# A cumulative sum in attention: VectorE scan over reversed keys in place of transposes and triangular matmuls

## The diff under test

The context is also stored with the tokens of each sequence in reversed order, and the first attention's keys and values come from that copy. With reversed keys the sum over the keys behind a key is a running sum from the left. The exponential is taken in the tile itself, without a transpose, in rows of 4 heads x 129 elements. The first element of each head stays at zero. A VectorE scan, state = keep x state + e, runs over the 516 elements, and `keep` is zero at each head's first element so that the sum starts anew. Elements 0 to 127 of a head are then the exclusive sums, and element 128 the total. On TensorE the transpose and the four matmuls with the triangular matrix of each unit go away. On VectorE the product with the distance (reading PSUM) and the small product of the reciprocal with the squared gamma go away and the scan comes in. On GpSimd a product of the sums with a table of distance times squared gamma comes in, with a table that is built once per program. The masks and the distance are written for reversed keys. The other three stages are not touched.

```diff
         later = sb("later", [P, P])
-        tri = sb("tri", [P, P])
         padmask = sb("padmask", [P, P])
...
         dist = sb("dist", [P, P])
+        distg = sb("distg", [P, 4, 4 * P])
+        keep = sb("keep", [P, 4 * (P + 1)])
         half16 = sb("half16", [P, 2])
...
         m2 = sb("m2", [P, 2, 4])
-        sm0 = sb("sm0", [P, 2, 4 * P])
-        e0 = sb("e0", [P, 2, 4 * P])
+        e0 = sb("e0", [P, 2, 4, P + 1])
         rz = sb("rz", [P, 2, 4])
...
-        scores, turned, sums, attn_out = bank("scores"), bank("turned"), bank("sums"), bank("attn_out")
+        scores, turned, values, attn_out = bank("scores"), bank("turned"), bank("values"), bank("attn_out")
         ffn = bank("ffn")
...
         scored, maxed, taken = sig("scored", UA), sig("maxed", UA), sig("taken", UA)
-        less1, turned1, exp1 = sig("less1", UA), sig("turned1", UA), sig("exp1", UA)
-        summed, recip1, distanced = sig("summed", UA), sig("recip1", 2 * UA), sig("distanced", UA)
+        less1, exp1, cumulated = sig("less1", UA), sig("exp1", UA), sig("cumulated", UA)
+        distg_ready, recip1, distanced = sig("distg_ready", 0), sig("recip1", UA), sig("distanced", UA)
         normed = sig("normed", UA)
...
             (wk0[:], a["wk0"]), (wv0[:], a["wv0"]), (bk0[:], a["bk0"]), (bv_r[:], rows(a["bv0"], D)),
-            (gam[:], rows(a["gammas"], H0)), (half16[:], a["half16"]), (tri[:], a["tri"]), (later[:], a["later"]),
+            (gam[:], rows(a["gammas"], H0)), (half16[:], a["half16"]), (later[:], a["later"]),
             (ident[:], a["ident"]), (dist[:], a["dist"]),
...
             cT_d = a["cT"].rearrange("(c q) t -> q c t", q=P)
+            cR_d = a["cR"].rearrange("(c q) t -> q c t", q=P)
             x_d = a["x"]
...
                 eng.dma_start(xT[:], xT_d[:, :, bass.ts(p, T2)]).then_inc(a_loaded.sem, 16)
-                eng.dma_start(cT[:], cT_d[:, :, bass.ts(p, T2)]).then_inc(a_loaded.sem, 16)
+                eng.dma_start(cT[:], cR_d[:, :, bass.ts(p, T2)]).then_inc(a_loaded.sem, 16)
...
             V.memset(v0[:], 1.0)
+            V.memset(e0[:], 0.0)
+            V.memset(keep[:].rearrange("q (n k) -> q n k", n=4)[:, :, 1:P + 1], 1.0)
+            V.memset(keep[:].rearrange("q (n k) -> q n k", n=4)[:, :, 0], 0.0)
             V.memset(v1[:], 1.0)
...
             pool.wait_ge(set_up.sem, SETUP_A)
+            for j in range(4):
+                V.tensor_tensor(distg[:, j, :].rearrange("q (c e k) -> q c e k", c=2, e=2),
+                                dist[:].unsqueeze(1).unsqueeze(1).broadcast_to([P, 2, 2, P]),
+                                gam2[:].rearrange("q (c j e) -> q j c e", c=2, j=4)[:, j, :, :].unsqueeze(3)
+                                .broadcast_to([P, 2, 2, P]), ALU.mult).then_inc(distg_ready.sem, 1)
+            pool.wait_ge(distg_ready.sem, 4)
...
-                V.tensor_tensor(out_.rearrange("q (n k) -> q n k", n=4), in_.rearrange("q (n k) -> q n k", n=4),
-                                m.unsqueeze(2).broadcast_to([P, 4, P]), ALU.subtract).then_inc(done.sem, 1)
+                V.tensor_tensor(out_, in_, m.unsqueeze(2).broadcast_to([P, 4, P]), ALU.subtract).then_inc(done.sem, 1)
+
+            def heads(ap):
+                return ap.rearrange("q (n k) -> q n k", n=4)
...
                 if pos % 2 == 1 and 0 <= u < UA:
+                    d = heads(dec0[:, u % 2, :])
+                    pool.wait_ge(cumulated.sem, cumulated.at(p, u + 1))
+                    pool.wait_ge(turned2.sem, turned2.at(p, u - 1))
+                    V.tensor_tensor(d, e0[:, u % 2, :, 0:P], heads(distg[:, u % 4, :]), ALU.mult).then_inc(distanced.sem, 1)
                     pool.wait_ge(distanced.sem, distanced.at(p, u + 1))
-                    d = dec0[:, u % 2, :].rearrange("q (n k) -> q n k", n=4)
+                    pool.wait_ge(recip1.sem, recip1.at(p, u + 1))
                     V.tensor_tensor(d, d, rz[:, u % 2, :].unsqueeze(2).broadcast_to([P, 4, P]),
...
                     pool.wait_ge(maxed.sem, maxed.at(p, s + 1))
-                    pool.wait_ge(turned1.sem, turned1.at(p, s - 1))
-                    less(sm0[:, s % 2, :], sc0[:, s % 4, :], m1[:, s % 2, :], less1)
+                    pool.wait_ge(normed.sem, normed.at(p, s - 1))
+                    less(e0[:, s % 2, :, 1:P + 1], heads(sc0[:, s % 4, :]), m1[:, s % 2, :], less1)
                 u = s - 2
...
                     pool.wait_ge(maxed2.sem, maxed2.at(p, u + 1))
-                    less(dec0[:, u % 2, :], dec0[:, u % 2, :], m2[:, u % 2, :], less2)
+                    less(heads(dec0[:, u % 2, :]), heads(dec0[:, u % 2, :]), m2[:, u % 2, :], less2)
...
                     pool.wait_ge(maxed3.sem, maxed3.at(p, v + 1))
-                    less(sc3[:, 0, :], sc3[:, 0, :], m3[:, v % 2, :], less3)
+                    less(heads(sc3[:, 0, :]), heads(sc3[:, 0, :]), m3[:, v % 2, :], less3)
...
                 if pos % 2 == 1 and s < UA:
-                    act.wait_ge(turned1.sem, turned1.at(p, s + 1))
-                    act.wait_ge(summed.sem, summed.at(p, s - 1))
-                    S.activation(e0[:, s % 2, :], turned[:], ACT.Exp).then_inc(exp1.sem, 1)
+                    act.wait_ge(less1.sem, less1.at(p, s + 1))
+                    S.activation(e0[:, s % 2, :, 1:P + 1], e0[:, s % 2, :, 1:P + 1], ACT.Exp).then_inc(exp1.sem, 1)
...
                     dve.wait_ge(v_proj.sem, v_proj.at(p, 1))
-                    V.tensor_tensor(v0[:, :, :, 0:DH0], sums[:].rearrange("q (b n d) -> q b n d", b=PAIR, d=DH0),
+                    V.tensor_tensor(v0[:, :, :, 0:DH0], values[:].rearrange("q (b n d) -> q b n d", b=PAIR, d=DH0),
                                     bv_r[:].rearrange("q (n d) -> q n d", d=DH0).unsqueeze(1).broadcast_to([P, PAIR, H0, DH0]),
...
                 u = s - 1
-                if pos % 2 == 1 and 0 <= u < UA:
-                    dve.wait_ge(summed.sem, summed.at(p, u + 1))
+                if pos % 2 == 0 and 0 <= u < UA:
+                    dve.wait_ge(exp1.sem, exp1.at(p, u + 1))
+                    e = e0[:, u % 2, :, :].rearrange("q n k -> q (n k)")
+                    V.tensor_tensor_scan(e, keep[:], e, 0.0, ALU.mult, ALU.add).then_inc(cumulated.sem, 1)
+                    dve.wait_ge(cumulated.sem, cumulated.at(p, u + 1))
                     dve.wait_ge(normed.sem, normed.at(p, u - 1))
-                    dve.wait_ge(turned2.sem, turned2.at(p, u - 1))
-                    V.reciprocal(rz[:, u % 2, :], heads(sums[:])[:, :, P - 1]).then_inc(recip1.sem, 1)
-                    dve.wait_ge(recip1.sem, recip1.at(p, 2 * u + 1))
-                    rzu = rz[:, u % 2, :].rearrange("q (c e) -> q c e", c=2)
-                    V.tensor_tensor(rzu, rzu, gam2[:].rearrange("q (c j e) -> q j c e", c=2, j=4)[:, u % 4, :, :],
-                                    ALU.mult).then_inc(recip1.sem, 1)
-                    V.scalar_tensor_tensor(heads(dec0[:, u % 2, :]), heads(sums[:]), 0.0,
-                                           dist[:].unsqueeze(1).broadcast_to([P, 4, P]),
-                                           ALU.max, ALU.mult).then_inc(distanced.sem, 1)
+                    V.reciprocal(rz[:, u % 2, :], e0[:, u % 2, :, P]).then_inc(recip1.sem, 1)
...
                     score_unit(0, p)
-                    pe.wait_ge(distanced.sem, distanced.at(p, 0))
-                    project_tokens(sums, tokens([cT]), [wv0]).then_inc(v_proj.sem, 1)
+                    pe.wait_ge(v_ready.sem, v_ready.at(p, 0))
+                    project_tokens(values, tokens([cT]), [wv0]).then_inc(v_proj.sem, 1)
                 elif pos % 2 == 0 and pos // 2 < UA:
...
                 s = pos // 2
-                if pos % 2 == 1 and s < UA:
-                    pe.wait_ge(less1.sem, less1.at(p, s + 1))
-                    pe.wait_ge(exp1.sem, exp1.at(p, s))
-                    pe.wait_ge(exp2.sem, exp2.at(p, max(s - 2, 0)))
-                    turn_heads(turned, sm0[:, s % 2, :]).then_inc(turned1.sem, 1)
                 u = s - 3
                 if pos % 2 == 0 and 0 <= u < UA:
-                    pe.wait_ge(exp1.sem, exp1.at(p, min(u + 3, UA)))
+                    pe.wait_ge(exp2.sem, exp2.at(p, u))
                     pe.wait_ge(less2.sem, less2.at(p, u + 1))
...
                     pe.wait_ge(exp2.sem, exp2.at(p, u + 1))
+                    if u == 0:
+                        pe.wait_ge(v_ready.sem, v_ready.at(p, 1))
                     if j == 0:
...
                     last.then_inc(weighed.sem, 1)
-
-            def attention_sums(pos, p):
-                u = pos // 2 - 1
-                if pos % 2 == 0 and 0 <= u < UA:
-                    pe.wait_ge(exp1.sem, exp1.at(p, u + 1))
-                    if u == 0:
-                        pe.wait_ge(v_ready.sem, v_ready.at(p, 1))
-                    pe.wait_ge(distanced.sem, distanced.at(p, u))
-                    for n_ in range(4):
```

(16 more changed lines are left out.)

## What the kernel has to compute

```python
scores = einsum('bhqd,bhkd->bhqk', q, k) / sqrt(dk)
p = softmax(where(allow, scores, NEG))            # causal
p = p * allow
distcum = cumsum(p, axis=-1)
disttotal = sum(p, axis=-1, keepdims=True)
position_effect = abs(idx[:, None] - idx[None, :])
dist_scores = sqrt(clip((disttotal - distcum) * position_effect, 0.0, None))
gamma = -softplus(gammas)
total_effect = clip(exp(dist_scores * gamma), 1e-5, 1e5)
attn = softmax(where(allow, scores * total_effect, NEG))
out = einsum('bhqk,bhkd->bhqd', attn, v)
...  # output projection, layer norm, feed-forward, layer norm
...  # second layer: a Mamba2 block, then cross attention over the context
```

## Where the time went without the edit

| what | value |
|---|---|
| time, median of 3 runs | 1862.47 us (1859.13 to 1866.93) |
| span of the profiled execution | 1852.8 us |
| TensorE busy, matmuls | 1682.0 us (91%), 10184 instructions |
| TensorE busy, weight loads | 1484.4 us (80%) |
| VectorE busy | 1337.4 us (72%), 2591 instructions |
| ScalarE busy | 893.9 us (48%) |
| GpSimd busy | 723.3 us (39%), 571 instructions |
| chain that ended last, by engine | PE 61%, DVE 15%, issue 13%, POOL 9%, ACT 2% |
| of it, triangular matmuls (L1125) | 6% |
| of it, both transposes of the first attention (L1061, turned) | 6% |
| of it, VectorE's convolution taps (L872) | 3% |

### Its profile

One profiled execution on the slowest core, in us unless ns is written; L12 is line 12 of the kernel. 1 busy time (PEld: TensorE's weight loads), 2 busy tenths in 40 slices (PEclk: granted clock), 3 DMA queues, 4 the chain that ended last, 5 costly groups with the idle time before them and its releaser, 6 DMA issues.

```text
span 1852.8 us, 29246 instructions
## 1 busy us (share of the span) xinstructions
PE 1682.0 (91%) x10184; PEld 1484.4 (80%) x10184; DVE 1337.4 (72%) x2591; ACT 893.9 (48%) x1829; POOL 723.3 (39%) x571
## 2 busy tenths in 40 slices
PE   5878999999999999999999999999999999988785
PEld 4777787978889797978879797888979797876674
DVE  2755868778786877878687877878687786766542
ACT  2334546454464655455464645446465545544421
POOL 2334444534253453535253453425344353432010
PEclk7688889898998989898998989899898989888765
DMA  5000000000000000000000000000000000000000
GB/s 185 1 18 1 24 1 24 1 30 1 29 0 21 7 0 28 0 28 0 28 1 1 27 0 28 0 28 0 23 6 0 28 0 18 1 12 1 12 6 6
DMA packets 25530, 28.93 MB, mean 16 GB/s; under 512 B 3975, under 2 KB 21767, under 8 KB 25223
## 3 DMA queue, kind: packets, MB, share of 16 engines
q1 hardware_dynamic: 25478, 28.26, 4.8%
HBM read 24.05 MB, written 4.19 MB: 15 GB/s over the span
## 4 chain that ended last, share of the span: by engine, by line
PE 61%; DVE 15%; issue 13%; POOL 9%; ACT 2%; DVEq 0%; SPq 0%; POOLq 0%
PE mamba L1028 8%; PE ffn L1155 7%; PE scores L1068 6%; PE turned L1061 6%; PE cross L1028 6%; PE sums L1125 6%; PE ffn L1028 4%; PE attn_out L1113 3%; POOL dec L381 3%; POOL dec L389 3%; PE cross L1272 3%; DVE acc L872 3%; PE cross L1068 3%; PE sums L1028 3%; DVE dec L773 2%
## 5 line engine op out<-in xcount | busy, mean ns | idle before, releaser
L381 POOL TENSOR_TENSOR sm<-sc,m 128x512 f32<-128x512 f32 x128 | 149.3, 1167 | 575.8 <-DVE m L787 549.8
L389 POOL TENSOR_TENSOR dec<-dec,rz 128x512 f32<-128x512 f32 x128 | 176.0, 1375 | 164.5 <-DVE dec L773 164.5
L515 ACT ACTIVATE e<-turned 128x512 f32<-128x512 f32 x128 | 76.0, 593 | 288.5 <-PE turned L1061 288.4
L381 POOL TENSOR_TENSOR dec<-dec,m 128x512 f32<-128x512 f32 x128 | 144.0, 1125 | 84.8 <-DVE m L797 84.8
L1125 PE MATMUL sums<-tri,e 128*128 128x128 f32 x1024 | 175.7, 328 | 0.1
L1068 PE MATMUL scores<-k,q 32*128 32x128 f32 x1024 | 167.5, 309 | 1.0 <-DVE k L753 1.0
L381 POOL TENSOR_TENSOR sc<-sc,m 128x512 f32<-128x512 f32 x64 | 69.1, 1080 | 253.9 <-DVE m L949 253.9
L1125 PEld LDWEIGHTS sums<-tri,e 128*128 128x128 f32 x1024 | 165.6, 244 | 2.6 <-issue 1.5
L1068 PEld LDWEIGHTS scores<-k,q 32*128 32x128 f32 x1024 | 140.2, 208 | 16.1 <-issue 8.9
L1113 PEld LDWEIGHTS attn_out<-v,e 128*128 128x128 f32 x1024 | 141.0, 213 | 5.7 <-ACT e L511 4.5
L1113 PE MATMUL attn_out<-v,e 128*128 128x17 f32 x1024 | 139.5, 270 | 4.2 <-ACT e L511 4.2
(11 more groups left out here) (205 smaller groups left out, 4232.9 us busy)
## 6 DMA issues: line engine op xcount, KB each, us to landing
xT<-in_xT SPq DMA_DIRECT2D x16, 256.0 KB, 2.7
cT<-in_cT SPq DMA_DIRECT2D x16, 256.0 KB, 3.0
xin<-in_x SPq DMA_DIRECT2D x16, 256.0 KB, 3.4
cTc<-in_cT SPq DMA_DIRECT2D x16, 256.0 KB, 2.7
out<-co SPq DMA_DIRECT2D x16, 256.0 KB, 2.2
win<-in_win SPq DMA_DIRECT2D x1, 1288.0 KB
w<-in_w SPq DMA_DIRECT2D x1, 1024.0 KB
wk<-in_wk SPq DMA_DIRECT2D x2, 256.0 KB, 3.7
```

The costliest lines, as they stand in the source:

```text
L381: V.tensor_tensor(out_.rearrange("q (n k) -> q n k", n=4), in_.rearrange("q (n k) -> q n k", n=4), m.unsqueeze(2).broadcast_to([P, 4, P]), ...
L389: V.tensor_tensor(d, d, rz[:, u % 2, :].unsqueeze(2).broadcast_to([P, 4, P]), ALU.mult).then_inc(normed.sem, 1)
```

## Expected

TensorE was taken to bound the steady part, except a third of each pass through VectorE's taps. From 1862 us, 167 came off, 67 returned as discount and 5 for tables: about 1767, stated 1765 us, 8 in 10 between 1695 and 1825.

## Timing with the edit

The edit cost 10.0% of the run time.

The kernel after takes 2046.94 us (median of 4 runs, 2041.68 to 2048.41), against 1864.4 us before. The ratio is 1.100, with a 95% interval of 1.0958 to 1.1043: a loss of 183 us, where a gain of about 100 was forecast.

A forecast was written before the change was run, and what follows sets the result against it.

The forecast's parts named there:

- its sum: Whole kernel: 1862 - 167 + 67 + 5, about 1767 us, stated as 1765 us.
- the discount of two fifths: Taken off the 167 us for VectorE's fixed order and third of the pass, and TensorE's lower clock: 67 us.
- its sentence on the other side: GpSimd's work in one position, VectorE stalled before its scan, clock near 0.80: near 1875 us; slower by over 0.5%: 0.07.
- GpSimd's slack: GpSimd's added product: 1.2 us each, 150 us in all; its 39% becomes some 50%, with slack in most positions.
- some 9%, 167 us, can come back: TensorE's triangular matmuls and first transposes in the chain that ended last: about the most of the span that removal returns.
- 0.14 us more a unit, 18 us in all: VectorE loses 681 and 406 ns a unit and gains a 1229 ns scan.

## Afterwards

### Why the prediction was wrong

The kernel became 10% slower, 2047 us against 1864, where 1765 us had been forecast.

**The main cause is where the scan stands in VectorE's fixed order.** The change put it at the head of the even position, one position earlier than the product that it replaces. There it waits for an exponential that ScalarE reaches only behind a wait of its own for TensorE. In the pass that was read, in its first third, VectorE stood still for 3.11 us. Behind that come the scan's 1.23 us and slower convolution taps (the multiply-adds of the Mamba block's convolution). TensorE's wait for h, the cross attention's input that VectorE centres behind the taps, grew from 1.7 to 7.5 us. A second such link, in position 6, kept TensorE's product of the values with the second softmax waiting for 2.9 us. Moving the scan and its reciprocal one position later, one line of the kernel, brought the time from 2047 to 1942 us (ratio to the kernel before 1.100 to 1.047). With GpSimd's product left out in both, the same move brought 2037 to 1846 us (1.100 to 0.992), which is the whole of the loss. The step of the prediction that failed is its sum: it adds up durations by engine, and a delay by order is in it only as part of the discount of two fifths for the fixed order and the clock, which can shrink the gain and never turn it. It named the stall for the exponential only in its sentence on the other side, with a time of 1875 us and a chance of 7%.

**The second cause is GpSimd's new product, and it shows only once the scan is out of the way.** The prediction took GpSimd's slack as proof that the product was free, and GpSimd was indeed busy for only 46% of the span. But it works beside VectorE. With the scan moved later, VectorE's product of the damped scores took 1413 ns with GpSimd's product and 899 ns without, and the kernel took 1942 and 1846 us (ratio 1.047 and 0.992). With the scan in its early place leaving the product out changed nothing (2037 us against 2047, ratio 1.0997 against 1.100). The Trainium skill, in "GPSIMD Engine Reference", section "8. Key points", says that GpSimd shares its SBUF interfaces with VectorE and contends with instructions that have two SBUF inputs or run in a two-port mode. The trace agrees for the first kind: the damped product reads two SBUF tensors and took 1413 ns with GpSimd's product and 899 ns without, while a reduction of the same size, with one input, took 686 ns in both kernels.

**The step "some 9%, 167 us, can come back" failed as well.** TensorE's work at full clock fell about as counted: by 10.8 us of a pass of 106, where 9% is 9.5 us. But with the transposes and triangular matmuls removed and nothing put in their place, and the orders of all engines as they were, the kernel took 1850 us, ratio 0.998 (0.994 to 1.002). TensorE's mean granted clock had fallen from 0.87 to 0.79 in the profiled run: of a pass it spent 44 us at the lower of its two levels (1.2 GHz, a granted clock of 0.50) in place of 21, by the pass's mean clock of 0.80 against 0.90, and that took 11 us of TensorE's time. That this was on the path is shown by adding work: 4.8 us of matmuls a pass that nothing reads, placed in front of three of TensorE's stalls, raised the clock to 0.85 and took the time to 1816 us (ratio 0.979, 0.976 to 0.981). How much of the 9% a clock of 0.87 would give back isn't settled, since 0.85 was the highest that such matmuls reached where they fit into the stalls; 2% is what was seen. The prediction had the clock in it, but as part of the two fifths taken off; in this kernel the removal came out at nothing. Whether the clock took all of the rest isn't shown, since other engines' waits, such as VectorE's of 2.6 to 3.9 us for TensorE and ScalarE, were not removed in any run.

The Trainium skill, in "TensorE: Matmul & The Clock Gate", section "What's actually happening", says that throttled is the default state and that activity lifts it. The trace agrees in part. In the kernel with the removal alone the clock fell to 0.50 at 828 us, 1.8 us behind a stall of 2.6 us. But at 872.3 us it fell while TensorE was busy, 0.7 us before a stall of 2.4 us began, and it then stayed at 0.50 through 20 us (878.5 to 898.5) in which TensorE was busy for 19.68. There activity did not lift it, and the measurement decides. So what makes the clock fall in a given place stays open; that filling the stalls raised its mean is measured.

**A low clock is not the cause of the 10%, though it looks like it.** The kernel after shows a clock of 0.77, and a reader of the page would blame it. But moving the scan one position later left the clock at 0.77 and took 105 us off. Filling its stalls with matmuls that nothing reads and that are shorter than the stalls brought the clock to 0.83 and the time only to 2030 us (ratio 1.095, interval 1.091 to 1.098, against 1.096 to 1.104). Putting the removed amount of work back on TensorE made it 2118 us (ratio 1.142). Where VectorE's order makes the stalls, the low clock costs little.

**VectorE's term, "0.14 us more a unit, 18 us in all", counted only the instructions that were swapped.** For those it was right: the scan less the two products that went away came to 0.17 us a unit, 22 us in all. Measured were 111.5 us more of busy time, since instructions that the change doesn't touch became longer: the damped product rose from 756 to 970 ns (27 us over 128), the taps from 511 to 594 (24 us over 288 instructions) and a product of the Mamba block from 931 to 1338 ns (13 us over 32), beside smaller ones.

What stays open: of the 5.5 points that GpSimd's product costs with the scan later, no run splits what VectorE loses by running beside it from what the longer chain through GpSimd costs. VectorE's damped product alone is 66 us of busy time, and the kernel lost some 100 us.

### What to carry to other kernels

Where every engine works through a fixed order for several interleaved stages, the place of a new instruction can cost more than its length: before summing durations, look in the timeline for what it waits for, whether that engine is behind a wait of its own, and which instruction of another stage stands behind it. One position later or earlier is the first thing to try. Work taken from the engine that seems to bound the kernel is worth its share of the chain only if the stalls don't grow and the granted clock holds, so forecast the clock as its own term; and the slack of an engine is no proof that work given to it is free: here it made an instruction of the busy engine half as long again.

### What the runs showed of the hardware

- TensorE stayed at a granted clock of 0.50, the lower of its two levels, for 20 us in which it was busy for 19.68 us, in the kernel with the removal alone (878.5 to 898.5 us). The clock had fallen 6 us earlier: read in half microseconds it is 1.00 up to 872.0 us and 0.50 from 872.5 us, while TensorE's matmuls run until 873.0 us by the profile (whose ends of matmuls are modelled) and its stall of 2.4 us comes behind them.
- The clock also fell with no stall near in the kernel before. There TensorE was busy without a gap in the 20 us below, and in the 10 us ahead of them, and the clock (third column from the right) went from 1.00 to 0.50:

```profile
1074.00:1079.00 5.00, 5.00 (x30) 4.31 (x29) 2.70 (x7) 2.03 (x4) 4.23 (x4) 1.00 0.00 0
1079.00:1084.00 5.00, 5.00 (x38) 4.78 (x38) 4.43 (x8) 2.12 (x6) 1.08 (x2) 0.88 0.00 0
1084.00:1089.00 5.00, 5.00 (x25) 4.78 (x25) 4.81 (x8) 1.82 (x4) 2.08 (x2) 0.50 0.00 0
1089.00:1094.00 5.00, 5.00 (x24) 4.74 (x24) 3.90 (x10) 2.58 (x4) 2.41 (x2) 0.50 0.00 0
```

- Useless matmuls can make a kernel faster: with the removal alone, 4.8 us of them a pass moved it from 1850 to 1816 us (ratio 0.998 to 0.979). With somewhat more than twice as many the ratio was 0.995.
- What GpSimd's and VectorE's elementwise work cost each other depends on which instructions meet. With the scan one position later, the taps fell from 594 to 512 ns, and the damped product rose from 970 to 1413 ns, with the same instructions on both engines; GpSimd's normalisation rose from 1209 to 1559 ns. It isn't always VectorE that becomes longer: in this stretch of the kernel after, six taps take 2.45 us, as they do at 907.20 us with GpSimd idle, and GpSimd's addition, whose mean is 1506 ns with the scan one position later, takes 3.91 us.

```profile
925.00 2.45 DVE L882 SCALAR_TENSOR_TENSOR acc<-cin,convw,acc 128x256 f32<-128x256 f32 x6
925.01 3.91 POOL L430 TENSOR_TENSOR x1b<-x1b,ln1b_r 128x512 f32<-128x512 f32 x1
```
